# Bias of the first feed-forward layer: in the PSUM accumulator by VectorE for blocks 0 and 3 of each tile, by TensorE for blocks 1 and 2

### Which function is being tuned?

```python
# stage 0: x += stencil(x); stages 1, 2: x += layernorm adapter (down, relu, up); stage 3:
h   = gelu(einsum('lbd,df->lbf', z, W1) + b1)      # 512 -> 2048, b1 is what the change is about
h   = _ln(h, g1, be1)
phi = _ln(einsum('lbf,fd->lbd', h, W2) + b2, g2, be2)   # 2048 -> 512
s   = (1 - a) * s + a * phi[l]                     # over the 16 layers l, in order
# every 4th l: s = _ln(gelu(concat(s, checkpoint) @ Wt + bt), gt, bet)
x   = x + stack(s)
```

### What was edited?

For blocks 0 and 3 of each tile the bias matmul is left out and VectorE adds 256 x b1 (128 x 512, float32, held in all partitions) to the accumulator bank in place, before Gelu, which waits for that. For blocks 1 and 2 the bias matmul is kept, ahead of the 12 others instead of behind them. In the first 20 slots VectorE's addition stands before the other events of its slot, later behind them, ahead of the adapter's work (`adapted`).

```diff
+ADDED = (0, 3)
-        b1r = sb("b1r", [P, F], F16)
+        b1r = sb("b1r", [P, F // 2], F16)
+        b1v = sb("b1v", [P, D])
+        b1add = {ADDED[0]: late[:, 1], ADDED[1]: b1v[:, :]}
...
-            sp.dma_start(b1_raw, spread(b1).to_broadcast([2, F])).then_inc(s_b1ld, 16)
+            sp.dma_start(b1_raw, spread(b1[D:3 * D]).to_broadcast([2, F // 2])).then_inc(s_b1ld, 16)
+            for fc in ADDED:
+                sp.dma_start(b1add[fc], spread(b1[fc * D:(fc + 1) * D]).to_broadcast([P, D])).then_inc(s_b1v, 16)
...
-                act.wait_ge(w1_done, q + 1)
+                if fc in ADDED:
+                    act.wait_ge(b1_added, n * len(ADDED) + ADDED.index(fc) + 1)
+                else:
+                    act.wait_ge(w1_done, q + 1)
...
+            def add_bias(q):
+
+                fc, h = q % FB, hp[:, q % 2]
+                if fc in ADDED:
+                    dve.wait_ge(w1_done, q + 1)
+                    dve.wait_ge(s_b1v, 32)
+                    stt(h, b1add[fc], WS, h, ALU.mult, ALU.add, b1_added)
...
+                if 0 <= g < 5 * FB:
+                    add_bias(g)
                 for e in SLOT[g]:
                     if e[0] not in ("CW",):
                         event(e)
+                if 5 * FB <= g < NQ:
+                    add_bias(g)
                 for e in SLOT[g]:
                     adapted(e)
...
+                if fc not in ADDED:
+                    pe.matmul(h, ones[:, 0], b1r[:, (fc - 1) * D:fc * D], start=True, stop=False)
                 for k in range(NT):
                     for u, v in ((0, 0), (0, 1), (1, 0)):
-                        pe.matmul(h, x3t[:, u, k, j * P:(j + 1) * P], w1s[:, v, k, cols],
-                                  start=(k == 0 and u == 0 and v == 0), stop=False)
-                pe.matmul(h, ones[:, 0], b1r[:, cols], start=False, stop=True).then_inc(w1_done, 1)
+                        last = pe.matmul(h, x3t[:, u, k, j * P:(j + 1) * P], w1s[:, v, k, cols],
+                                         start=(fc in ADDED and k == 0 and u == 0 and v == 0),
+                                         stop=(k == NT - 1 and u == 1))
+                last.then_inc(w1_done, 1)
```

More of the change, by code:

```diff
@@ L215, in build @@
         s_w2ld = [sem(f"s_w2ld{k}") for k in range(NT)]
-        s_b1ld, s_b1m, s_b1 = sem("s_b1ld"), sem("s_b1m"), sem("s_b1")
+        s_b1v, s_b1ld, s_b1m, s_b1 = sem("s_b1v"), sem("s_b1ld"), sem("s_b1m"), sem("s_b1")
         s_btm, s_bt = sem("s_btm"), sem("s_bt")
@@ L225, in build @@
         s_sld, s_betld = sem("s_sld"), sem("s_betld")
-        w1_done, gelu_done, hi_done, sq_done = sem("w1_done"), sem("gelu_done"), sem("hi_done"), sem("sq_done")
+        w1_done, b1_added, gelu_done, hi_done, sq_done = sem("w1_done"), sem("b1_added"), sem("gelu_done"), sem("hi_done"), sem("sq_done")
         lo_done, w2_done = sem("lo_done"), sem("w2_done")
@@ L290, in build @@
         w2_raw = [w2_place[c // NT][:, c % NT] for c in range(FC)]
-        b1_raw = ft[0:2].rearrange("p a b c -> p (a b c)").bitcast(F32)
+        b1_raw = ft[0:2].rearrange("p a b c -> p (a b c)").bitcast(F32)[:, 0:F // 2]
         bt_raw = late[0:2, 10]
```

### What does the profiler show before the change?

The page is one execution under the profiler, slowest core; times in us unless marked ns, Lnnn a source line. Parts: engine busy times, 40 slices in busy tenths (PEclk is TensorE's granted clock), DMA queues, the critical chain, the costliest instruction groups (busy, mean ns, idle before and its releaser), DMA issues.

```text
span 1891.3 us, 25252 instructions
## 1 busy us (share of the span) xinstructions
PE 1717.2 (91%) x7732; PEld 756.0 (40%) x7732; DVE 1357.8 (72%) x2026; ACT 793.7 (42%) x1787; POOL 854.9 (45%) x1083
## 2 busy tenths in 40 slices
PE   0637979999999999999999999999999999999996
PEld 0113334444444444444444444444444444444442
DVE  6566777868676786868677686868678686867433
ACT  3154434444444444444444444444444344444331
POOL 4193444545444454535445453545444454543112
PEclk9868989999999999999999999999999999999998
DMA  8406555465646456565545446566555556555321
GB/s 246 122 18 145 112 121 125 103 132 115 142 93 140 87 105 133 107 148 118 134 97 121 100 100 139 110 148 115 131 99 103 113 106 142 118 107 101 79 55 47
DMA packets 568051, 216.21 MB, mean 114 GB/s; under 512 B 520424, under 2 KB 536808, under 8 KB 565226
## 3 DMA queue, kind: packets, MB, share of 16 engines
q1 hardware_dynamic: 565228, 206.21, 51.6%
q10 hardware_dynamic: 2688, 8.39, 1.2%
HBM read 71.91 MB, written 16.78 MB: 47 GB/s over the span
## 4 chain that ended last, share of the span: by engine, by line
PE 42%; DVE 23%; POOL 12%; issue 11%; DMA 6%; SPq 3%; ACT 3%; DVEq 0%; POOLq 0%; ACTq 0%
PE hp L920 16%; PE phi L934 15%; POOL tiny L429 5%; DMA late<-late 4%; DVE late L682 4%; PE fp L985 4%; DVE tiny L717 3%; DVE y L682 3%; DVE hl L682 3%; PE fp L901 3%; DVE xr L682 3%; POOL lh L429 2%; PE fp L968 2%; POOL x L429 2%; POOL la L429 2%
## 5 line engine op out<-in xcount | busy, mean ns | idle before, releaser
L920 PE MATMUL hp<-w1s,x3t 128*128 128x512 f16 x3072 | 713.6, 382 | 55.1 <-DVE late L682 46.2
L934 PE MATMUL phi<-w2s,late 128*128 128x512 f16 x3072 | 712.9, 382 | 39.5 <-DMA late<-late 39.3
L429 POOL TENSOR_TENSOR tiny<-tiny 128x1 f32<-128x1 f32 x544 | 271.4, 499 | 885.0 <-DVE tiny L686 625.4
L920 PEld LDWEIGHTS hp<-w1s,x3t 128*128 128x128 f16 x3072 | 300.2, 99 | 432.2 <-DVE late L682 57.4
L934 PEld LDWEIGHTS phi<-w2s,late 128*128 128x128 f16 x3072 | 299.1, 98 | 416.7 <-DMA late<-late 58.8
L561 ACT ACTIVATE hp<-hp 128x512 f32<-128x512 f32 x256 | 148.9, 582 | 438.4 <-PE hp L922 437.4
L682 DVE SCALAR_TENSOR_TENSOR late<-hp,late 128x512 f16<-128x512 f32 x256 | 174.4, 681 | 74.0 <-ACT late L567 74.0
L682 DVE SCALAR_TENSOR_TENSOR xr<-y,tiny,xr 128x512 f32<-128x512 f32 x128 | 173.5, 1356 | 74.2 <-POOL tiny L429 74.2
L553 ACT ACTIVATE hl<-xr 128x512 f16<-128x512 f32 x128 | 80.5, 629 | 345.0 <-DVE xr L682 345.0
L553 ACT ACTIVATE late<-hp 128x512 f16<-128x512 f32 x256 | 152.8, 597 | 49.7 <-DMA late<-late 42.2
L567 ACT ACTIVATE late<-hp 128x512 f16<-128x512 f32 x256 | 151.6, 592 | 0.0
(11 more groups left out here) (104 smaller groups left out, 1716.5 us busy)
## 6 DMA issues: line engine op xcount, KB each, us to landing
xin<-in_x SPq DMA_DIRECT2D x16, 1024.0 KB
out<-xr SPq DMA_DIRECT2D x48, 256.0 KB, 2.9
wraw<-in_L_cond_W SPq DMA_DIRECT2D x32, 256.0 KB, 3.0
xin<-in_x SPq DMA_DIRECT2D x32, 252.0 KB
wraw<-in_L_cond_down_w SPq DMA_DIRECT2D x16, 256.0 KB, 2.8
wraw<-in_L_cond_up_w SPq DMA_DIRECT2D x16, 256.0 KB, 3.3
vec<-in_L_cond_ln_g SPq DMA_DIRECT2D x16, 256.0 KB
late<-in_L_cond_W ACTq DMA_DIRECT2D x4, 1024.0 KB, 15.1
```

The costliest lines, as they stand in the source:

```text
L429: pool.tensor_tensor(out_, a, b, op).then_inc(done, 1)
L920: pe.matmul(h, x3t[:, u, k, j * P:(j + 1) * P], w1s[:, v, k, cols], start=(k == 0 and u == 0 and v == 0), stop=False)
L934: last = pe.matmul(phi[:, n % 2], ht[:, q % 4, u, k], w2s[:, v, NT * fc + k], start=(fc == 0 and k == 0 and t == 0), stop=(fc == FB - 1 an ...
```

### What were the times without the change?

| What | Value |
|---|---|
| Median of 3 runs | 1895.91 us (1894.17 to 1899.45) |
| The profiled execution: time, span | 1893.15 us, 1891.3 us |
| TensorE busy | 1717.2 us, 91% |
| VectorE busy | 1357.8 us, 72% |
| ScalarE busy | 793.7 us, 42% |
| GpSimd busy | 854.9 us, 45% |
| Chain that ended last | TensorE 42%, VectorE 23%, GpSimd 12%, issue 11%, DMA 6% |

### What happened to the run time?

Run time went up by 6.2%.

| | before | after |
|---|---|---|
| Median | 1895.04 us | 2012.43 us |
| Ratio, 95% interval | | 1.062 [1.0596, 1.0644] |
| Span of the profiled execution | 1891.3 us | 2011.2 us |
| TensorE busy | 1717.2 us | 1723.5 us |
| TensorE not busy (span less busy) | 174.1 us | 287.7 us |

The kernel became 6.2% slower, 117 us. In the spans, 119.9 us apart, TensorE's time without work rose by 113.6 us. Its busy time did not fall with the 128 matmuls that are gone, but rose by 6.3 us. VectorE is busy for 74 us more, and still for only 71% of the span.

What follows compares the result with a forecast made beforehand. TensorE was taken to bind most of the run, VectorE the ends of adapter stretches. Per period 1.76 - 1.38 = 0.4 us gained, 6 us over 16, plus about 1.5 us at the end: 1896 - 7.5, about 1888 us, range 1869 to 1912.

Steps and rivals of the forecast that it cites:

- the removed matmuls: On TensorE: 128 of 256 bias matmuls gone, 0.22 us each, 28 us at most, 1.76 us a period.
- Over most of the run TensorE binds: In a period of 16 slots: TensorE busy 112.17 of 115 us at full granted clock, VectorE 86.00 us.
- The price of one addition: On VectorE: 0.69 us, from the same operation on a PSUM bank of this size; 128 make about 88 us.
- Most additions should fall into VectorE's idle time.: On VectorE: most additions hidden, as ahead of the first adapter tile, where it idles 3.65 us for TensorE.
- two additions a period: Slots 7 and 12, inside the adapter stretches where VectorE lags: charged in full, 2 x 0.69 = 1.4 us a period.
- The delay of Gelu by 0.69 us: Blocks 0 and 3: Gelu, low half and transpose 0.69 us later at each addition; charged only in the strongest opposing case.
- the prediction's strongest rival: VectorE stands still for up products; 64 x 0.69 - 28 = 16 us lost, 1912 us; slower by over 0.3%: chance 0.25.
- The clock: On TensorE: full granted clock in the period of 16 slots; no term for a change of it.

### Why was the prediction wrong?

The forecast was 1888 us with a range of 1869 to 1912 us; the kernel took 2012.43 us. The main cause is a new dependence. Gelu of blocks 0 and 3, half of all blocks, now waits for VectorE, at a place in VectorE's order behind unrelated work, and VectorE then waits for Gelu to make the low half. With this wait kept and the addition cut to one column, the kernel took 1968.26 us, against 1892.52 us with neither: about 76 us by the ratios, 1.0372 and 0.9972, in which VectorE still spent 28.5 us on the one-column operations. The additions' own time is the second cause, about 41 us: with operations of the same size on VectorE, for which Gelu did not wait, it took 1934.77 us. The same additions with the same waits, moved to right behind the low half of the block before, took 1921.55 us. The forecast had put the wait at nothing in its sum, the work at about 21 us, and the removed matmuls at 28 us gained.

- **"Over most of the run TensorE binds", so each matmul taken out is time gained.** This failed. It rested on 112.17 us busy of 115 in one stretch. With 128 bias matmuls simply gone the kernel took 1892.52 us for 1896.96 us: 4.4 us where 128 x 0.22 = 28 us had been counted on. In the profiled execution of that kernel, the longest of its ten, the freed time had turned into waits (193.7 us not busy for 174.1, most of the difference for low halves and their transposes) and into slower matmuls (14.6 us less busy, not 28, at a mean clock of 0.969 for 0.975). That fits a chain of nearly the same length beside TensorE, through VectorE, ScalarE and the transposes; no run measured that chain by itself. In the chain of waits of the kernel before TensorE had 42%, and that view was left unused. The Trainium skill, in Perfetto Trace Analysis, Identifying the Most-Contended Engine, says that the share of matmul busy time is not a good measure of how close a kernel is to roofline, as pipelined matmuls look smaller in the trace. No run here measures that distance; what this case shows is that a stretch with TensorE busy for 97.5% did not make its matmuls worth their time, with 4.4 us gained.
- **The price of one addition, 0.69 us, 88 us in all.** Right: 88.3 us in the profile of the kernel after.
- **"Most additions should fall into VectorE's idle time."** This failed. It held ahead of the first adapter tile, where VectorE's idle time went from 3.65 us to 1.68 us ahead of the addition and 0.17 us behind it. But VectorE waited for the up product in only 40 of its 128 additions. At the other 88 it came later than TensorE, and ScalarE's wait ahead of Gelu ended with the addition in all 128 cases. I had charged two additions a period, 1.38 us; the work alone costs about 41 us in the run, 2.6 us for each of 16 periods, at this place in the order. Its price is not fixed: at the earlier place work and wait together cost 29 us over the kernel with neither (1921.55 and 1892.52 us).
- **The delay of Gelu by 0.69 us.** This is the step that was mis-sized most. The sum had it at nothing; only the prediction's strongest rival charged it, with 64 x 0.69 us, and came to 1912 us. It measured about 76 us. What delays Gelu is not the length of the addition but the queue ahead of it: in a block 0 in the middle of the run, Gelu began 10 us after the product's end, for 2.7 us in the same block of the kernel before, since the addition stood behind adapter work, the low half of the block before and two stencil operations. Before, ScalarE did Gelu, copy and square while VectorE was busy elsewhere. Now VectorE, having released Gelu, reaches the low half of the same block too soon and stands still: 60 times, 122.7 us, for 29 times, 74.0 us. With the addition moved right behind the low half of the block before, these waits fell to 28 times, 39.3 us, and the whole kernel to 1921.55 us. The move shortens the queue ahead of the addition and also puts work between it and the low half; which of the two gives how much stays open. The Trainium skill, in PSUM — Partial Sum Buffer, Engine vs sequencer instructions, states that VectorE's and ScalarE's queues are strictly first in, first out; the traces agree, as the addition ran only after the 1.73 us and 1.41 us operations ahead of it although its product had been ready for about 9 us.
- **The clock.** It was read as full and left at that. The mean fell from 0.975 to 0.96. One place where it fell, in four stretches of the kernel after: ahead of, in and behind waits of TensorE (columns: length, then busy time of TensorE, its weight loads, VectorE, ScalarE, GpSimd, the granted clock, DMA):

```profile
896.00:911.00 15.00, 14.34 (x68) 6.30 (x67) 12.53 (x20) 3.88 (x9) 8.62 (x12) 1.00 0.33 64
911.00:918.70 7.70, 4.78 (x21) 1.85 (x20) 4.44 (x4) 3.29 (x7) 3.79 (x4) 0.96 0.55 129
918.70:922.80 4.10, 4.10 (x15) 1.50 (x13) 3.31 (x4) 3.64 (x10) 1.26 (x1) 0.66 0.54 104
922.80:940.00 17.20, 17.20 (x81) 7.74 (x80) 16.21 (x26) 6.11 (x14) 8.22 (x11) 1.00 0.62 115
```

After a wait of 2.70 us for a low half the clock is granted at 0.66 in the next 4.1 us, a mean of time at 1.2 GHz and time at 2.4 GHz. The 12 matmuls of the block there take 4.21 us where others take 2.75 us. So this wait cost more than its own length. Not every one does: behind a wait of 1.99 us at 1031.03 us the 12 matmuls took 2.75 us at a clock of 1.00. Of the groups of 12 that the timeline shows whole behind the first 180 us, 19 of 480 took over 3 us, at granted clocks of 0.50 to 0.88, together 30 us more than at 2.75 us each; before it was 5 of 474 and 7 us. That is most of the reason why TensorE's busy time rose by 6.3 us while its work fell by an estimated 28 us.

The moved order of the bias matmul, which the prediction passed over, changed nothing: the kernel before with all four bias matmuls in front of the others took 1896.49 us.

### What carries over to other kernels?

Before taking work off an engine that is busy for 97.5% of a stretch, ask what the run would gain if that work vanished altogether; here it was 4.4 us. A chain of waits with 42% for that engine gave a hint, a rough one: with the bias matmuls only moved in front, at the same time of the run, the share was 38%. When a step between two engines is given to a third, price the place in the third one's order, not the length of the operation: a place behind unrelated work cost 91 us more than the place right behind the previous low half, with the same instructions (2012.43 and 1921.55 us). And where the third engine also has the next step of the same data, it can come to that step too soon and stand still, unless other work lies between the two (60 stops here, 28 with the moved addition).

### What did the runs show of the hardware that was not expected?

The full cost of a wait on TensorE had not been counted: behind a 2.70 us wait the granted clock was 0.66 for 4.1 us, and 12 matmuls took 4.21 us instead of 2.75 us. After another wait, of 1.99 us, it stayed at 1.00. And an engine standing still in its order need not cost anything: in the kernel with 128 operations on VectorE for which Gelu did not wait, VectorE stood 90.1 us for the up product, and with that wait taken away too the time was 1935.61 us against 1934.77 us.
